# Full attention on two row tiles: 48 stack rows a head, stacks built on TensorE, no trip through DRAM

## The chip, the cores and the metric

The kernel runs on the 8 cores of one Trainium2 chip, the same program on each with its own inputs and no traffic between cores. The metric is the device time of the slowest core in microseconds (us). Four sequences of 512 tokens are given to four pairs of cores; a core returns 256 of its sequence's tokens, which are its "own" half.

## The reference

Four layers follow one another on `x` (4, 512, 256), with one conditioning vector and 64 context tokens a sequence; 16 heads of 16 channels everywhere.

```python
# layer 0                                   (sites self0, cross0, mlp0)
x = x + g * self_attn_in_windows_of_128(ln(x) * (1 + sc) + sh)
x = x + g * top16_cross_attn(ln(x) * (1 + sc) + sh, context)
x = x + g * swiglu(ln(x) * (1 + sc) + sh)
# layer 1                                   (cross1)
x = x + cross_attn(ada_ln(x), ada_ln(context))
# layers 2 and 3, alike                     (self2, cross2, mlp2; self3, cross3, mlp3)
q, k, v = split((ln(x) * (1 + sc) + sh) @ W_qkv + b_qkv)
a = softmax(einsum('bhqd,bhkd->bhqk', q, k) * 16 ** -0.5)   # all 512 x 512 scores of each head
x = x + g * (einsum('bhqk,bhkd->bqhd', a, v) @ W_proj + b_proj)
x = x + cross_attn(ln(x), context)
x = x + g * (gelu((ln(x) * (1 + sc) + sh) @ W1 + b1) @ W2 + b2)
```

The change is in the full self attention of layers 2 and 3. The weights of some layers are scaled up so far that scores must be exact nearly to fp32.

## The kernel before, in words

**Lanes, tiles, sites.** A core holds its whole sequence as two lanes of 256 tokens (`LANES`), each two tiles of 128 tokens (`TT`). Up to mlp2 both lanes are computed; in self3, cross3 and mlp3 (`ONE_LANE`) only the own lane asks queries, while keys and values are still made for both.

**Order of work.** `program_order` lists every piece of work with its parts (engine and cost from `COSTS`), what it needs, and what slots it takes: 8 PSUM banks of 512 fp32 columns, 8 probability buffers `pr`, 4 `pT` and so on. `Schedule.run` is a list planner: at each step it takes the part that can begin first and, among equals, the one with the longest way left plus the hand-set offsets `AHEAD`, `AHEAD_BY_STAGE`, `AHEAD_OF_ALL`. From it comes a fixed instruction order for each engine, and every engine runs its own in order, with semaphore waits. DMAs are all issued from SP's queue.

**Full attention (`kind == "full"`).** Scores are wanted at fp32 exactness from the one-pass fp32r products. Queries and keys are split into a high part (written by ScalarE, L1135) and a low part (VectorE, L1359), and each head gets a *stack* of contraction rows: in `Qs` 64 rows with high and low queries of its 16 channels, in `Ks` 64 rows with the fitting keys (`STACK = 4 * D`), and two more rows that carry the negated row maximum (high, low) against ones, `MR = STACK + 2`. All products use the full 128 rows, the rest being cleared. There are 12 *units* (`core_units`): lane and group of 4 heads, 8 in self2 and 4 in self3. For each unit:

- "maxima": 8 products of 128 x 512 (L1812, queries as weights), each into its own bank, and 8 VectorE reductions (L1486);
- "maxima rows": a transpose of the 128 x 8 maxima (L1820), two VectorE operations for high and low (L1495, L1498), a DMA to DRAM (L946), and after its landing a DMA from DRAM into two rows of `Qs` (L951);
- "core scores": 8 banks of two products of 128 x 256 (L1831, keys as weights, so the scores come out transposed), and 8 exponentials by ScalarE straight from PSUM (L1249);
- "core values": for each 128 keys four products of 32 columns on the four column tiles (L1845; each is two records in the trace), then a copy (`core o4`, L1190), two transposes (L1678) and the division (`core split`, L1509, L1512).

**Making the stacks.** Heads 0 to 7 (groups 0 and 1): "gather", products with 0/1 selectors `pick` (L1793), whose result ScalarE copies to `Qs` or `Ks` (L1258). Heads 8 to 15: SP stores the parts to DRAM ("store", L914, L918) and loads them in the stack's layout ("stack", L932, L935). "clear" writes the ones and zeros of the spare rows on GpSimd: for each site 4 times a memset of `Ks` and one of `Qs` (L1041, L1043), after mlp0 and mlp2.

**Memory.** An arena of two halves: `Qs` fills the first, `Ks` the second. The MLP's hidden values lie in the first half, and the high part of its split weights `wH` in the second. So the split of mlp2's and mlp3's weights (4 pieces each: ScalarE's copy L1227, then GpSimd's subtraction L1086) waits for the last core values of the site before.

Of the kernel before, what the change touches and what calls it, by code (L numbers as in the profile page):

```python
# [18 lines left out]
F32 = mybir.dt.float32  # L19
# [31 lines left out]
PIECES = GH * L // BANK  # L51
HP = GH // PIECES
PICKED = GROUPS // CH
# [147 lines left out]
def last_user_of_weights(site):  # L201
# [45 lines left out]
def cut(cost):  # L247
# [15 lines left out]
LANE_STAGES = ("stats", "norm", "bias", "turn in", "q", "k", "v", "store", "blocks", "raw", "scores", "select", "shift", "exp",  # L263
# [7 lines left out]
AHEAD_BY_STAGE = {"mods": {"early": 60, "late": -900}, "context turn": {"cross1": -300, "cross3": -300},  # L271
# [4 lines left out]
                  "weights": {"cross2": 16.7}, "selectors": {"cross0": 14.1}, "core split": {"cross3": -6.5},  # L276
                  "load": {"mlp0": 32.4}, "stack": {"cross3": -52}, "core o4": {"self0": -154.5}}
# [115 lines left out]
def program_order():  # L393
# [35 lines left out]
    for si, s in enumerate(SITES):  # L429
# [33 lines left out]
        for u in range(LANES):  # L463
# [44 lines left out]
            if kind == "full":  # L508
                for w in projected(si, u)[:-1]:
                    add(("store", si, u, w), f"store {w}", needs=[(w, si, u)])  # L510
                continue
# [1371 lines left out]
```

## Time and profile before

| | |
|---|---|
| time, median of 3 runs | 466.41 us (465.14 to 470.23) |
| the profiled execution | 468.68 us |
| its slowest core | core 5, span 467.0 us (cores: 457.0 to 467.0) |
| busy on that core | TensorE 388.6, VectorE 305.6, ScalarE 233.7, GpSimd 160.2 us |
| self2's units | about 221 to 298 us from the span's start |
| self3's units | about 374 to 414 us |

All rows are of core 5. "Span" runs from its first to its last instruction; 1.7 us of the execution's time lie outside. Granted clock: 1.00 is TensorE at 2.4 GHz, 0.50 at 1.2 GHz.

### The profile page before, as it was taken

The page shows a single profiled execution, that of the slowest core. Times are in us where ns is not written, and L with a number is a line of the kernel's source. Part 1 is how long each engine was busy: PE and PEld are TensorE (multiplying, and loading weights), DVE is VectorE, ACT ScalarE, POOL GpSimd, SP SyncE. Part 2 cuts the span into 40 slices and gives each one's busy share as a digit, 9 for nine tenths or more (in the row PEclk, how much of TensorE's full clock was granted, in tenths as well). Part 3 has the DMA queues.
Part 4 walks back from the last instruction along what each step waited for, and adds up shares of the span by engine and source line. Part 5 has one row for each costly group of instructions (what it writes and reads, how often), then busy time and mean ns, then how long its engine had stood idle before and what let it go on. Part 6 is the DMA issues. An engine that isn't in the chain of part 4 may idle for free.

```text
span 467.0 us, 8131 instructions; the slowest of 8 cores (457.0 to 467.0 us)
## 1 busy us (share of the span) xinstructions
PE 388.6 (83%) x2747; PEld 301.7 (65%) x2747; DVE 305.6 (65%) x963; ACT 233.7 (50%) x468; POOL 160.2 (34%) x193
## 2 busy tenths in 40 slices
PE   3999998129879998999679999977999959956767
PEld 3755776116669996779566766655898836535457
DVE  2288587998669647773977892585666598323534
ACT  1665946225554204947146757735642535762542
POOL 7032452468851017980000001372044900046030
PEclk9988888555888888999979999978999997995979
DMA  7998404000003005116800000030032740000000
GB/s 198 272 317 256 152 1 115 0 1 1 1 8 107 1 1 155 37 37 188 207 3 4 4 4 4 0 112 2 11 105 58 261 122 4 2 1 0 1 1 24
DMA packets 22933, 32.45 MB, mean 69 GB/s; under 512 B 1834, under 2 KB 18284, under 8 KB 22636
## 3 DMA queue, kind: packets, MB, share of 16 engines
q1 hardware_dynamic: 22892, 31.92, 23.3%
q8 instruction: 23, 0.38, 0.3%
q14 instruction: 18, 0.15, 0.1%
HBM read 28.67 MB, written 3.24 MB: 68 GB/s over the span
## 4 chain that ended last, share of the span: by engine, by line
PE 58%; DVE 16%; ACT 4%; issue 3%; POOL 2%; DMA 1%; DVEq 0%; POOLq 0%; ACTq 0%
PE pad L1743 9%; PE pad L1719 9%; PE pad L1831 6%; PE pad L1845 5%; PE pad L1582 5%; PE pad L1812 4%; PE pad L1670 3%; DVE rk L1312 3%; PE pad L1637 3%; DVE nm L1486 3%; PE pad L1648 3%; PE pad L1793 3%; PE pad L1678 2%; DVE ht L1335 2%; PE pad L1559 2%
## 5 line engine op out<-in xcount | busy, mean ns | idle before, releaser
L1249 ACT ACTIVATE pr<-pad 128x512 f32<-128x512 f32 x96 | 52.4, 602 | 38.5 <-PE pad L1831 38.1
L1486 DVE TENSOR_REDUCE nm<-pad 128x1 f32<-128x512 f32 x96 | 60.9, 679 | 10.3 <-PE pad L1812 10.1
L1086 POOL TENSOR_TENSOR wL<-wM,wH 128x1024 fp32r<-128x1024 f32 x14 | 33.2, 2375 | 72.7 <-ACT wH L1227 72.5
L1019 POOL TENSOR_SCALAR rstd<-mv 128x1 f32<-128x1 f32 x36 | 8.0, 221 | 145.8 <-DVE mv L1330 144.5
L1648 PE MATMUL pad<-ident,pr 128*128 128x128 f32 x176 | 29.7, 310 | 23.3 <-POOL pr L1080 18.3
L1831 PE MATMUL pad<-Qs,Ks 128*128 128x256 f32 x192 | 41.4, 311 | 1.8 <-DMA Qs<-maxima_rows 1.8
L1648 PEld LDWEIGHTS pad<-ident,pr 128*128 128x128 f32 x176 | 22.1, 156 | 32.0 <-issue 14.7
L1831 PEld LDWEIGHTS pad<-Qs,Ks 128*128 128x128 f32 x192 | 34.3, 202 | 12.9 <-DVE nm L1486 3.9
L1582 PE MATMUL pad<-hT,wA 128*128 128x256 f32 (+1 forms) x152 | 40.4, 426 | 1.7 <-issue 1.7
L1812 PE MATMUL pad<-Ks,Qs 128*128 128x512 f32 x96 | 40.0, 450 | 0.0
L1582 PEld LDWEIGHTS pad<-hT,wA 128*128 128x128 f32 x152 | 32.0, 228 | 8.5 <-issue 4.1
L1431 DVE TENSOR_REDUCE mx<-pad 128x8 f32<-128x512 f32 (+1 forms) x36 | 24.5, 681 | 18.8 <-PE pad L1637 18.2
L1179 ACT ACTIVATE pT<-pad 128x512 f32<-128x512 f32 x44 | 25.1, 595 | 19.8 <-PE pad L1648 19.7
L1210 ACT ACTIVATE act_out<-pad,bcol 128x256 f32<-128x256 f32 x40 | 17.7, 473 | 32.5 <-PE pad L1719 29.9
L1173 ACT ACTIVATE pr<-pr 128x512 f32<-128x512 f32 x44 | 26.9, 628 | 12.0 <-DVE pr L1436 11.7
L1845 PE MATMUL pad<-pr,vp 128*32 128x256 f32 x384 | 29.2, 393 | 1.3 <-ACT pr L1249 1.3
L1743 PE MATMUL pad<-wA,hT 128*128 128x256 f32 x96 | 27.1, 418 | 3.4 <-ACT hT L1195 2.2
L1335 DVE TENSOR_SCALAR ht<-x,mv,rstd 128x256 f32<-128x256 f32 x36 | 24.2, 678 | 7.1 <-POOL rstd L1022 6.9
L1436 DVE TENSOR_TENSOR pr<-pad,mx 128x512 f32<-128x512 f32 x36 | 24.9, 692 | 3.2
L1719 PE MATMUL pad<-hH,wL 128*128 128x256 f32 x112 | 25.7, 314 | 1.0 <-ACT hH L1101 1.0
L1101 ACT ACTIVATE hT<-pad,modT 128x256 f32<-128x256 f32 (+1 forms) x32 | 15.8, 551 | 20.0 <-PE pad L1559 17.7
L1719 PE MATMUL pad<-hL,wH 128*128 128x256 f32 x112 | 24.8, 306 | 0.2 <-DVE hL L1350 0.2
(146 smaller groups left out, 930.8 us busy)
## 6 DMA issues: line engine op xcount, KB each, us to landing
wM<-in_L_xcond_w_m SPq DMA_DIRECT2D x1, 2048.0 KB, 13.5
wM<-in_L_xcond_W_mlp SPq DMA_DIRECT2D x2, 1024.0 KB, 8.9
stack_keys<-k_parts SPq DMA_DIRECT2D x16, 128.0 KB, 3.5
Ks<-stack_keys SPq DMA_DIRECT2D x16, 128.0 KB, 3.1
wM<-in_L_xcond_fc_w SPq DMA_DIRECT2D x2, 1024.0 KB, 7.1
mod_early<-in_L_xcond_w_ada SPq DMA_DIRECT2D x1, 1792.0 KB, 15.3
Qs<-stack_queries SPq DMA_DIRECT2D x12, 128.0 KB, 3.0
wM<-in_L_xcond_w_m SPq DMA_DIRECT2D x1, 1024.0 KB, 15.8
```

Of the source, the lines that this page charges most:

```text
L1086: gp.tensor_tensor(wL[:, a_:b_], wM[:, a_:b_], wH[:, a_:b_].bitcast(F32), ALU.subtract) \
L1173: act.activation(pr[:, pr_slot[unit], :], pr[:, pr_slot[unit], :], ACT.Exp, scale=SCALE) \
L1249: act.activation(pr[:, pr_slot[who], :], whole(bank_of[who]), ACT.Exp, scale=SCALE) \
L1335: dve.tensor_scalar(hn[:, u, t, :], x[:, u, t, :], mv[:, u, t, 0:1], rstd[:, u, t:t + 1], ALU.subtract, ALU.mult).then_inc(vector.sem, vec ...
L1486: dve.tensor_reduce(nm[:, n % 2, e:e + 1], whole(bank_of[what, si, u, g, e]), AX.X, ALU.max, negate=True).then_inc(vector.sem, vector.mark ...
L1582: i = mm(cols(b, CH)[:, m, q_ts], weights[:, c, first + m * P:first + (m + 1) * P], hT[:, u, c, q_ts], start=(c == 0), stop=(c == CH - 1))
L1648: i = pe.transpose(whole(b)[:, j * P:(j + 1) * P], pr[:, pr_slot[unit], j * P:(j + 1) * P], ident[:, :])
L1719: i = mm(cols(b, 2)[:, j, :], w_[:, c, col:col + P], h_[:, u, c, :], start=(q == 0), stop=(q == len(terms) - 1))
L1743: i = mm(cols(b, TT)[:, 0, :], rows_, w_, start=(first and q == 0), stop=(what == "out" and q == len(terms) - 1))
L1812: mm(whole(b), Qs[:, g, j, u * L + t * P:u * L + (t + 1) * P], Ks[:, g, j, :], start=True, stop=True) \
L1831: i = mm(cols(b, HP)[:, j, :], Ks[:, g, part * HP + j, kt * P:(kt + 1) * P], Qs[:, g, part * HP + j, u * L:(u + 1) * L], start=True, stop= ...
L1845: i = mm(whole(b)[2 * D * j:2 * D * (j + 1), 0:L], vp[:, kt, GH * g + j, :], pr[:, slot, j % HP * L:(j % HP + 1) * L], start=(kt == 0), st ...
```

## The change

- A stack has 48 rows (`STACK = 3 * D`: the product low times low is left out) and 2 rows for the maximum. Two heads share the 128 partitions, at rows 0 and 64 (`SIDES`, `SIDE`), so `Qs` and `Ks` together fit in the arena's first half.
- "raw maxima" and "raw core" issue products in pairs, one on rows 0 to 47 (or 49) and one from row 64, each into its own bank; a pair takes two banks at once. There are as many products, reductions and exponentials as before.
- All 16 heads' stacks come from selecting products: 4 gathers for each lane and operand as before, now of 128 columns of weights. "store", "stack" and their DMAs go; "clear" goes. The ones come with the copy of the keys: ScalarE's Identity with the per-partition bias `max_rows`, which GpSimd makes at the start with three small additions.
- The maxima are split into high and low ahead of the transpose (VectorE, SBUF to SBUF, 128 x 8 each), the transposed 16 x 128 block is copied by ScalarE, and two DMAs go straight from SBUF to the rows of `Qs`.
- With `wH`'s half free, the weight split of mlp2 and mlp3 no longer waits for the core values; VectorE's first hidden values do.
- The columns of `vp` and `vc` beyond the first one of ones become zeros.
- `AHEAD`, `AHEAD_BY_STAGE` and `AHEAD_OF_ALL` have new values, so the order on every engine is planned anew, in all sites.

```diff
-PIECES = GH * L // BANK
-HP = GH // PIECES
-PICKED = GROUPS // CH
+SIDES = 2
+PAIRS = GH // SIDES
+SIDE = P // SIDES
+STACK = 3 * D
+MR = STACK + 2
...
-    "store q": (("sync", 1.0), ("DMA", 2.2)), "store k": (("sync", 1.9), ("DMA", 2.2)),
-    "stack": (("sync", 1.9), ("DMA", 2.2)), "selectors": (("pool", 4.5),),
-    "gather": (("tensor", 0.45), ("scalar", 0.55)), "clear": (("pool", 3.6),),
-    "maxima": (("tensor", 0.22), ("vector", 0.61)),
-    "maxima rows": (("tensor", 0.12), ("vector", 0.45), ("sync", 2.5), ("DMA", 2.2)),
-    "core scores": (("tensor", 0.22), ("scalar", 0.5)), "core values": (("tensor", 0.45),),
+    "selectors": (("pool", 4.5),), "gather": (("tensor", 0.47), ("scalar", 0.6)),
+    "raw maxima": (("tensor", 0.24),), "maxima": (("vector", 0.61),),
+    "maxima rows": (("vector", 0.3), ("tensor", 0.12), ("scalar", 0.25), ("sync", 0.9), ("DMA", 2.0)),
+    "raw core": (("tensor", 0.24),), "core scores": (("scalar", 0.5),), "core values": (("tensor", 0.45),),
...
-AHEAD = {"self0": (108.5, 97.1), "cross0": (-212.6, -12.7), "mlp0": (104, 84), "cross1": (62.8, 2.8),
-         "self2": (-79.2, -209.2), "cross2": (-442.3, -78.2), "mlp2": (-90, 37), "self3": (-437.1, 55.1),
-         "cross3": (53.4, -5.5), "mlp3": (21.7, 23.9)}
+AHEAD = {"self0": (63.2, 61.2), "cross0": (20, 0), "mlp0": (-20, -40), "cross1": (140, 80), "self2": (-504.6, -127),
+         "cross2": (-600, 344.7), "mlp2": (22.8, 118.3), "self3": (-100, 0), "mlp3": (0, 1163.4)}
...
-            free = last_core_values(si) or [("mods", 0, "early", 1)]
+            free = [] if last_core_values(si) else [("mods", 0, "early", 1)]
...
-                    add(who, f"up {kind}", needs=turned + [("weights", si, n - 1)],
+                    add(who, f"up {kind}", needs=turned + [("weights", si, n - 1)] + last_core_values(si),
...
-        Qs = in_arena("Qs", [P, GROUPS, GH, SEQ], F32R, 0)
-        Ks = in_arena("Ks", [P, GROUPS, GH, SEQ], F32R, 1)
+        Qs = in_arena("Qs", [P, GROUPS, LANES, PAIRS, L], F32R, 0)
+        Ks = in_arena("Ks", [P, GROUPS, PAIRS, SEQ], F32R, 0, lane_bytes)
...
-                    sp.dma_start(nm_dram[n % 2].rearrange("s (r q) -> r s q", q=P), nmT[:, n % 2]) \
-                        .then_inc(max_out.sem, max_out.mark((name, u, g)))
-                    sp.wait_ge(max_out.sem, max_out.at((name, u, g)))
...
+                    sp.wait_ge(scalar.sem, scalar.at(("maxima turned", name, u, g)))
+                    for r in range(SIDES):
+                        rows_ = slice(r * GH * TT, (r + 1) * GH * TT)
+                        sp.dma_start(Qs[r * SIDE + STACK:r * SIDE + MR, g, u].rearrange("s j q -> s (j q)").bitcast(F32),
+                                     nmT[rows_, n % 2, :]) \
+                            .then_inc(load_max[u][g].sem, load_max[u][g].mark((name, r)))
...
+                if what == "raw maxima":
+                    u, g, m = k
+                    j, t = divmod(m, TT)
+                    for r in range(SIDES):
+                        claim([bank_of["maxima", si, u, g, r, m]], (vector, ("maxima", name, u, g, r, m)))
...
+                    for r in range(SIDES):
+                        rs_ = slice(r * SIDE, r * SIDE + STACK)
+                        mm(whole(bank_of["maxima", si, u, g, r, m]), Qs[rs_, g, u, j, t * P:(t + 1) * P],
+                           Ks[rs_, g, j, :], start=True, stop=True) \
...
+                    for j in range(PAIRS):
+                        for r in range(SIDES):
+                            rs_ = slice(r * SIDE, r * SIDE + MR)
+                            i = mm(cols(bank_of["core scores", si, u, g, kt, r], PAIRS)[:, j, :],
+                                   Ks[rs_, g, j, kt * P:(kt + 1) * P], Qs[rs_, g, u, j, :],
+                                   start=True, stop=True)
```

## Rows read from the trace of the kernel before

**Rows 1.** The page, part 1: busy us, share of the span, instructions

```profile
PE 388.6 (83%) x2747; PEld 301.7 (65%) x2747; DVE 305.6 (65%) x963; ACT 233.7 (50%) x468; POOL 160.2 (34%) x193
```

**Rows 2.** Stages: window, us, busy us (instructions) per engine, granted clock, DMA share, GB/s

```profile
226.00:237.00 11.00, 4.93 (x24) 3.11 (x22) 9.66 (x19) 0.52 (x2) 0.00 (x0) 0.83 0.65 134
237.00:285.00 48.00, 47.90 (x409) 33.45 (x409) 37.70 (x81) 33.16 (x65) 2.85 (x5) 0.97 0.01 4
...
374.00:416.00 42.00, 33.24 (x248) 20.35 (x247) 24.16 (x48) 23.95 (x44) 1.71 (x2) 0.92 0.12 32
```

**Rows 3.** Timeline inside self2's units: start, us, engine, line, operation, releaser

```profile
244.81 0.28 SPq L946 DMA_DIRECT2D maxima_rows<-nmT  x1
...
248.42 0.64 PE L1845 MATMUL pad<-pr,vp 128*32 128x256 f32 x8
...
248.99 0.50 PE L1831 MATMUL pad<-Qs,Ks 128*128 128x256 f32 x2
...
252.31 0.40 PE L1812 MATMUL pad<-Ks,Qs 128*128 128x512 f32 x1
...
252.54 0.40 PE L1831 MATMUL pad<-Qs,Ks 128*128 128x256 f32 x2
...
252.78 0.40 PE L1812 MATMUL pad<-Ks,Qs 128*128 128x512 f32 x1
...
280.43 0.26 SPq L946 DMA_DIRECT2D maxima_rows<-nmT  x1
```

**Rows 4.** Groups by line and shape, window 220 to 285: count, busy us, mean ns, idle before

```profile
L1678 PE MATMUL pad<-ident,O 128*128 128x128 f32 x12 | 2.4, 282 | 0.1
...
L1486 DVE TENSOR_REDUCE nm<-pad 128x1 f32<-128x512 f32 x64 | 40.3, 678 | 6.1 <-PE pad L1812 6.1
...
L1495 DVE CAST nmT<-pad 8x128 fp32r<-8x128 f32 x8 | 2.2, 273 | 0.4 <-PE pad L1820 0.4
L1512 DVE TENSOR_TENSOR ht<-pad,rs 128x128 f32<-128x128 f32 x6 | 1.7, 291 | 0.2
L1509 DVE RECIPROCAL rs<-pad 128x8 f32<-128x8 f32 x6 | 1.2, 196 | 3.3 <-PE pad L1678 3.3
...
L1335 DVE TENSOR_SCALAR ht<-x,mv,rstd 128x256 f32<-128x256 f32 x2 | 0.8, 407 | 0.0
...
L1249 ACT ACTIVATE pr<-pad 128x512 f32<-128x512 f32 x56 | 30.3, 604 | 21.7 <-PE pad L1831 21.7
...
L1190 ACT ACTIVATE O<-pad 128x256 f32<-128x256 f32 x6 | 2.3, 385 | 2.3 <-PE pad L1845 2.2
```

**Rows 5.** Timeline in cross1: products on 128 rows, and on two tiles of 64

```profile
184.81 1.99 PE L1582 MATMUL pad<-hT,wA 128*128 128x256 f32 x8
...
187.93 1.14 PE L1637 MATMUL pad<-kc,qT 64*128 64x256 f32 x8 [0.69 <-ACT qT L1135]
```

**Rows 6.** The chain of waits: start, us, what

```profile
230.38 4.22 DMA maxima_rows<-nmT
...
234.62 2.21 DMA Qs<-maxima_rows
...
302.69 2.06 DVE x L1288
...
307.06 2.69 DVE ht L1335 x2
...
358.28 1.28 issue
359.56 1.81 POOL Qs L1043
...
363.29 1.98 DVE ht L1335
...
422.93 2.43 DVE ht L1335
```

**Rows 7.** A stage of cross0, columns as in the second group

```profile
72.00:130.00 58.00, 35.46 (x224) 23.72 (x224) 49.12 (x404) 26.01 (x51) 35.31 (x37) 0.65 0.07 18
```

More of the change, by code:

```diff
@@ L558, in program_order @@
                 for t in range(TT)][-ST:]
-        for g in range(GROUPS):
-            add(("clear", si, g), "clear", needs=free)
         if ("selectors", first_full) not in plan.parts:
@@ L565, in program_order @@
             for w in projected(si, u)[:-1]:
-                for j in range(0, HC, 2):
-                    who = ("gather", si, u, w, j)
+                for g in range(GROUPS):
+                    who = ("gather", si, u, w, g)
                     add(who, "gather", needs=[(w, si, u), ("selectors", first_full)] + free, takes=[("bank", who, 0)],
                         leaves=[("bank", who, 1)])
-            for g in range(PICKED, GROUPS):
-                add(("stack", si, u, g), "stack", needs=[("store", si, u, w) for w in projected(si, u)[:-1]] + free +
-                    ([("stack", si, u, g - 1)] if g > PICKED else []))
@@ L582, in program_order @@
                     needs.append(("maxima rows", si, *core_units(s)[n - 2]))
[L583 to L584 removed]
+                previous = raw
+                add(raw, "raw maxima", needs=needs, takes=[("bank", who, 0) for who in pair])
+                for who in pair:
+                    add(who, "maxima", needs=[raw], leaves=[("bank", who, 0)])
             who = ("maxima rows", si, u, g)
[L586 to L588 removed]
+            add(who, "maxima rows", needs=[("maxima", si, u, g, r, m) for r in range(SIDES)
+                                           for m in range(PAIRS * TT)] +
+                ([("maxima rows", si, *core_units(s)[n - 1])] if n else []), takes=[("bank", who, 1)],
+                leaves=[("bank", who, 2)])
@@ L589, in program_order @@
             for kt in range(ST):
-                pieces = [("core scores", si, u, g, e) for e in range(PIECES * kt, PIECES * (kt + 1))]
+                raw, pieces = ("raw core", si, u, g, kt), [("core scores", si, u, g, kt, r) for r in range(SIDES)]
+                add(raw, "raw core", needs=[("maxima rows", si, u, g)] + ([scored] if scored else []),
+                    takes=[("bank", who, 0) for who in pieces])
+                scored = raw
                 for who in pieces:
-                    add(who, "core scores", needs=[("maxima rows", si, u, g)] + ([(scored, 0)] if scored else []),
-                        takes=[("bank", who, 0), ("pr", who, 0)], leaves=[("bank", who, 1)])
-                    scored = who
+                    add(who, "core scores", needs=[raw], takes=[("pr", who, 0)], leaves=[("bank", who, 0)])
@@ L707, in build @@
         mask = sb("mask", [P, HC])
+        max_rows = sb("max_rows", [P, 1])
         row_mask = sb("row_mask", [P, HR])
@@ L980, in _ @@
             gp.wait_ge(pool.sem, pool.at("mask"))
+            rows_of_maxima = [r * SIDE + STACK + low for r in range(SIDES) for low in range(2)]
+            gp.tensor_tensor(max_rows[:, :], ident[:, rows_of_maxima[0]:rows_of_maxima[0] + 1],
+                             ident[:, rows_of_maxima[1]:rows_of_maxima[1] + 1], ALU.add) \
+                .then_inc(pool.sem, pool.mark("max rows 2"))
+            for n, r in enumerate(rows_of_maxima[2:], 3):
+                gp.wait_ge(pool.sem, pool.at(f"max rows {n - 1}"))
+                gp.tensor_tensor(max_rows[:, :], max_rows[:, :], ident[:, r:r + 1], ALU.add) \
+                    .then_inc(pool.sem, pool.mark(f"max rows {n}"))
             for j in range(ROUND):
@@ new lines, in _ @@
+                    claim([b], (scalar, ("gathered", name, u, w, g)))
+                    pe.wait_ge(pool.sem, pool.all_of(("pick", *which, j) for which, copies in picks.items()
+                                                     for j in copies))
+                    pe.wait_ge(scalar.sem, scalar.at(("high", name, u, w, c)))
+                    pe.wait_ge(vector.sem, vector.at(("low", name, u, w, c)))
+                    for j in range(PAIRS):
+                        hs = slice(first + SIDES * j, first + SIDES * (j + 1))
+                        for low in range(2):
+                            i = mm(cols(b, PAIRS)[:, j, :],
+                                   pick[:, pick_of[w, low], hs].rearrange("p h r d -> p (h r d)"),
+                                   parts[w][:, low, c, ts].bitcast(F32R), start=(low == 0), stop=(low == 1))
```

246 lines of the change are left out of this document (90 added, 156 removed), and 9 rows, old and new, of the table AHEAD_BY_STAGE.

## The prediction, made before the changed kernel was run

> **What bounds the kernel now.** I read the page's busy shares, then the stages, then the timeline and the groups inside the full attention, then the chain. TensorE is busy 388.6 us of 467.0, VectorE 305.6 [rows 1]. The reader should see three things in the stages. From 237 to 285 us, inside self2's units, TensorE is busy 47.90 of 48 us at a clock of 0.97, and VectorE 37.70: here TensorE sets the pace. From 226 to 237 it is busy 4.93 of 11 us, with DMA at 0.65: here it waits. In self3's units, 374 to 416, nobody is full (33.24, 24.16, 23.95 of 42) [rows 2], so latencies count. The pace: the first DMA of a unit's maxima stands at 244.81 and, five units on, at 280.43, so 7.1 us a unit [rows 3].
>
> What fills these 7.1 us on TensorE: one product of L1812 and two of L1831 begin every 0.47 us (252.31 to 252.78), eight times a unit: 3.8. A block of values begins at 248.42 and the next product at 248.99: 0.57, four times: 2.3 [rows 3]. Two transposes of L1678 (2.4 us for 6 units) and the one of L1820, like one of them, make 0.6 [rows 4]. Sum 6.7, and the rest of 7.1 is other work. VectorE: eight reductions at 40.3/64 = 0.63 make 5.0; L1495 and its twin L1498 0.27 each; L1509 and L1512 0.20 and 0.29: together 6.1. ScalarE: eight exponentials at 30.3/56 = 0.54 make 4.3, L1190 0.39: 4.7 [rows 4].
>
> **The change, part by part.**
>
> *Two row tiles.* The trace has such pairs: in cross1, 8 records on tiles of 64 rows (4 pairs) take 1.14 us, and 8 records of the same 256 columns on 128 rows take 1.99 us [rows 5]. Taking one record's own 0.40 [rows 3] from each, a pair follows a pair after 0.25 and a single record the one before it after 0.23: two tiles run in the time of one. That is fp32; the stacks' products are fp32r, one record each, and no row shows these in pairs. Bounds for the 3.8 us of a unit: 1.9 if they overlap as the fp32 ones do, 3.8 if not at all. I take 1.9, since the nearest row has the same tiles and loads. TensorE then needs 1.9 + 2.3 + 0.6 = 4.8.
>
> *Changes of tiling.* Before, maxima, scores and transposes shared one tiling and only the values differed; now transposes and gathers differ from the scores as well, about two more changes each way in a unit. What one costs shows after the values: the first products of L1831 last 0.50 instead of 0.40, so 0.1 [rows 3], and I double that for the draining ahead of it as the upper bound. Four a unit add 0.4 to 0.8: TensorE 5.2 to 5.6. The Trainium skill ("TensorEngine Tiling (Array Packing)", Key Properties) says that a change of tiling mode drains the engine; the 0.50 row agrees. By that rule the gain of the pairs shrinks but does not vanish, as the sum just made has it.
>
> *Who is late next: VectorE.* Its 5.0 of reductions stay. High and low are now two operations on 128 x 8 from SBUF, nearest in size to L1509 at 0.20, against 2 x 0.27: 5.9 in all. ScalarE gets the copy of 16 x 128, nearest L1190's 0.39: 5.1. That copy waits for TensorE's turn, with exponentials queued behind it; as the turn needs only the two small operations, the wait should be some 0.3, and the order can put it after exponentials that are ready. A pair takes two of 8 banks at once, with one held for the values; so neither VectorE nor ScalarE is fed without gaps. I take 6.3 a unit, with 5.9 and 7.1 as ends.
>
> *Self2's units, first 221 to last 298.* Pace, six intervals of 0.8: 5. The first maxima's trip, 4.22 us to DRAM and 2.21 back [rows 6], was slow beside 134 GB/s of stack and weight traffic; now one DMA of about 2.2 and no stacks to wait for: 4, TensorE's idle time there being 6 [rows 2]. After the last unit's maxima the scores had TensorE shared with cross2; they follow closer now: 2. Sum 11, from 5 (pace unchanged) to 16.
>
> *Self3's front.* The clears stand on GpSimd between the statistics and rstd: 1.28 of "issue" (the memset at L1041 and its neighbour), 1.81 at L1043, and a VectorE operation of 1.98 [rows 6] that elsewhere takes 0.41 [rows 4]. Of this sum, 4.6, TensorE's own projections hide a little: 4. In self2 they lie beside cross1's work on TensorE and VectorE, where no row of the chain names them: 0.
>
> *Self3's four units.* 374 to 414. Four intervals at 6.3 for about 7.1: 3; and 1.4 + 0.3 less in the maxima's path, at the start and again where the last unit trails: 2. Sum 5, from 2 to 8.
>
> *Weight splits.* GpSimd's subtractions stand beside VectorE's SBUF work of cross2 and cross3: 2.06 for one operation, 2.69 for two, 2.43 for one [rows 6], each 0.41 by itself [rows 4], so 1.6 + 1.9 + 2.0 = 5.5 on the chain. Moved into the attention, they lie beside reductions from PSUM. But there VectorE's new 128 x 8 operations read SBUF and may be held up as these are, by up to 2 us; and ScalarE's copies of weights enter its queue ahead of exponentials, for which the next scores' banks wait. Removed 5.5, given back 1.5: 4, from 0 to 8 (more such pieces lie outside the chain now).
>
> *At nothing:* stores and stacks on SP (22 and 28 DMAs by the code, hidden but for the wait counted above; without them SP's queue is free for the maxima); the gathers (as many products; twice the columns of weights, under the neighbouring product); the bias of the keys' copy (ScalarE is free while projections fill TensorE, at most 1); `max_rows` and the memsets of `vp` (GpSimd's start, at most 1).
>
> *The new plan order.* It touches all sites, also the 205 us ahead of self2, where nothing else changes. No row prices it; the nearest is TensorE's idle time, 78 us of the span [rows 1], and a tenth of it, 8, is my bound either way. I take 0.
>
> **Sum:** 11 + 4 + 5 + 4 = 24 from 468.7, so 444.7 for the profiled execution, which is 2.3 above the median of the runs: 442.4.
>
> **The rivals.**
>
> *The pairs don't overlap in fp32r* (the change doesn't do what it says), or TensorE waits for two banks so often that 7.1 us a unit stays. For: no fp32r row; 8 banks for two streams of pairs. Against: [rows 5]. Then the pace's 5 + 3 and the 2 of the tail go: 24 - 10 = 14, so 452. The Trainium skill ("TensorE: Matmul & The Clock Gate", LDWEIGHTS) has weight loads cost by columns, not rows; were the loads of two tiles to follow one another, the scores' short products would gain nothing, which is half of this rival.
>
> *The new order costs elsewhere.* Half of the gain is lost in cross2, mlp2 or the first layers, as one lane waits behind the other: 24 - 8 = 16 at the upper bound, so 450.
>
> *All goes well:* 5.9 a unit, both tails closed, splits without collisions: 16 + 4 + 8 + 8 = 36, so 430.
>
> *The clock falls, and the kernel is slower.* With less to do, TensorE may be granted 1.2 GHz in the units. Its 5.5 us a unit would become up to 11, 3.9 above today's 7.1, for 12 units +47; less the 16 that other parts give: +31, so 497. In cross0 TensorE was busy 35.46 of 58 us and the clock stood at 0.65 [rows 7]; in self3's units it was busy 33.24 of 42 at 0.92 [rows 2]. I expect 5.5 of 6.3 us, 87%, well above both. It decides only if a unit's idle time comes to that of cross0; a site hit in part gives 470 and more.
>
> **How the numbers follow.** The forecast, 436 to 448: 0.52. Pairs without gain, around 452: 0.15. Order costs, around 450 and up to 458: 0.15. All well, around 430: 0.10. Clock or an order much worse, above 462: 0.06; nothing to be seen: 0.02. The predicted time is the likeliest case's, 442.5. The range 428 to 457 takes in the unknown costs and all but the last two cases and the edges. About 1% (4.7 us) is what a measurement of this kernel can tell from no change: faster 0.89, same 0.05, slower 0.06.
>
> **What would show each step.** Pairs of L1812's successor should begin within some 0.05 us of each other, and two banks of scores every 0.25 us or so; units every 6.3 us, with VectorE's reductions back to back and TensorE idle between them. TensorE's busy time falls by some 20 us. The wait between the maxima's turn and the first scores shrinks to 2 to 3 us. Self3's statistics are followed by rstd within 1 us. L1086's successor runs in the attention, and no VectorE operation of cross2 or cross3 takes 2 us. The prediction would be wrong if a unit stays at 7 us, if the clock in the units drops under 0.8, or if the stages ahead of 205 us move by more than 3 us.

## The result, and the profile after

The changed kernel takes 476.7 us (median of 9 runs, 474.9 to 498.3) where the kernel before takes 467.4 (10 runs on the same chips): a ratio of 1.021, with a 95% interval of 1.015 to 1.027. I had forecast 442.5, a ratio of 0.95. It is slower, by the rival to which I gave 0.06: the clock falls. How long it stays down differs much among the eight cores:

```profile
core 0: 469.5 us, clock 0.827
...
core 2: 475.0 us, clock 0.819
core 3: 460.1 us, clock 0.850
...
core 5: 459.5 us, clock 0.852
```

The page, parts 1 and 2 of the slowest core (2); in the last line each digit is the granted clock of a fortieth of the span, in tenths:

```profile
PE 404.6 (85%) x2747; PEld 291.8 (61%) x2747; DVE 298.1 (63%) x963; ACT 235.8 (50%) x480; POOL 132.7 (28%) x181
PEclk9988888666868889989965555798999996897979
```

Against [rows 1], TensorE has the same 2747 matrix products and is busy 16 us more, where I expected 20 less. The fives, a slice of 12 us each, are the 22nd to the 25th, from 249 to 297 us. Stages of core 2, as in [rows 2] (window, us, busy us and instructions by engine, granted clock, DMA share, GB/s):

```profile
232.00:240.00 8.00, 7.49 (x44) 4.79 (x42) 7.58 (x15) 3.42 (x8) 0.00 (x0) 1.00 0.01 3
240.00:250.00 10.00, 7.94 (x49) 3.74 (x47) 8.78 (x20) 4.14 (x9) 0.00 (x0) 0.53 0.01 2
250.00:270.00 20.00, 19.84 (x122) 8.80 (x118) 11.51 (x24) 9.39 (x20) 0.00 (x0) 0.50 0.01 2
270.00:290.00 20.00, 20.00 (x121) 8.99 (x114) 11.61 (x24) 9.56 (x21) 0.00 (x0) 0.50 0.01 2
290.00:303.00 13.00, 12.24 (x83) 5.81 (x81) 8.21 (x20) 6.10 (x13) 0.26 (x2) 0.76 0.01 3
...
72.00:130.00 58.00, 37.40 (x236) 25.59 (x236) 52.66 (x416) 28.67 (x56) 39.46 (x42) 0.70 0.02 8
```

Read the middle lines with care. TensorE is busy 19.84 and 20.00 of 20 us and still granted 0.50, that is 1.2 of 2.4 GHz. It is not idle and slow in turn, as in cross0 (last line; [rows 7]): it is full, at half speed. VectorE is busy 11.5 of 20 us, since its maxima arrive slowly. On core 5, the fastest, the same stretch comes back at about 263:

```profile
238.00:250.00 12.00, 9.88 (x55) 4.80 (x57) 9.90 (x22) 4.76 (x10) 0.00 (x0) 0.53 0.00 1
250.00:268.00 18.00, 17.67 (x127) 8.17 (x123) 12.05 (x25) 9.76 (x21) 0.00 (x0) 0.65 0.01 2
268.00:275.00 7.00, 6.55 (x71) 3.34 (x70) 6.44 (x15) 5.38 (x13) 0.00 (x0) 1.00 0.02 4
```

What happened ahead of the fall, on core 5 (timeline of TensorE; start, us, line, shapes, and in brackets the idle time before and what ended it):

```profile
237.58 0.28 PE L1780 MATMUL pad<-ident,nm_parts 128*16 128x128 f32 x1
238.30 1.34 PE L1772 MATMUL pad<-Ks,Qs 48*128 48x512 f32 x4 [0.45 <-ACT nmT L1220]
240.91 0.80 PE L1794 MATMUL pad<-Qs,Ks 50*128 50x256 f32 x4 [1.27 <-DMA Qs<-nmT]
242.21 0.37 PE L1780 MATMUL pad<-ident,nm_parts 128*16 128x128 f32 x1 [0.50 <-DVE nm_parts L1458]
```

And the stretches on both sides of the fall, columns as above:

```profile
236.00:238.80 2.80, 2.35 (x15) 1.45 (x15) 2.77 (x7) 0.79 (x3) 0.00 (x0) 1.00 0.00 0
238.80:250.00 11.20, 9.38 (x53) 4.58 (x55) 9.10 (x20) 4.60 (x9) 0.00 (x0) 0.50 0.01 1
```

L1780 turns the first unit's maxima; 3.33 us later the first scores start. That is the short trip I forecast (before, the DMA out alone took 4.22 us and the one back 2.21 [rows 6]). During this trip the clock falls, as it fell during the long one before. Idle time alone does not explain it: here the fall comes at 238.8, while the second unit's maxima run, with 0.45 us of idle TensorE since the turn and the 1.27 us still to come. Before, on the same core, it came in an idle stretch of 3.77 us that ended at 234.21. What brings the clock down in the busier stretch is not shown. In the kernel before it then stood at one half for 3 to 7 us on every core; here for 51, 41, 55, 21, 41, 24, 55 and 55 us on cores 0 to 7. What follows the fall is different: pairs of products on 48 and 50 rows.

### The profile page after: what moved, and what is told of

The parts are those of the page before. It is cut to its first block, busy times and chain, and to the rows that moved or that the text cites. A ratio compares the mean times of both kernels' runs of the same rounds, so it can differ in the third digit from the quotient of the medians.

```text
span 475.0 us, 8105 instructions; the slowest of 8 cores (459.5 to 475.0 us)
## 1 busy us (share of the span) xinstructions
PE 404.6 (85%) x2747; PEld 291.8 (61%) x2747; DVE 298.1 (63%) x963; ACT 235.8 (50%) x480; POOL 132.7 (28%) x181
## 4 chain that ended last, share of the span: by engine, by line
PE 71%; DVE 20%; ACT 3%; issue 3%; DMA 1%; POOL 1%; SPq 0%; DVEq 0%; ACTq 0%; POOLq 0%
PE pad L1704 12%; PE pad L1680 9%; PE pad L1811 7%; PE pad L1543 6%; DVE rk L1273 5%; PE pad L1794 4%; PE pad L1772 4%; PE pad L1609 4%; PE pad L1631 3%; DVE nm L1446 3%; DVE top L1268 3%; PE pad L1757 3%; PE pad L1639 3%; PE pad L1533 2%; PE pad L1520 2%
## 5 line engine op out<-in xcount | busy, mean ns | idle before, releaser
L1196 ACT ACTIVATE pr<-pad 128x512 f32<-128x512 f32 x96 | 50.9, 602 | 38.2 <-PE pad L1794 38.0
L1811 PE MATMUL pad<-pr,vp 128*32 128x256 f32 x384 | 41.1, 521 | 1.0 <-ACT pr L1196 0.9
L1543 PE MATMUL pad<-hT,wA 128*128 128x256 f32 (+1 forms) x152 | 38.9, 411 | 1.4 <-issue 1.4
L1543 PEld LDWEIGHTS pad<-hT,wA 128*128 128x128 f32 x152 | 30.7, 220 | 7.5 <-issue 3.6
L1704 PE MATMUL pad<-wA,hT 128*128 128x256 f32 x96 | 31.6, 465 | 3.0 <-ACT hT L1144 2.0
L1772 PE MATMUL pad<-Ks,Qs 48*128 48x512 f32 x96 | 30.1, 634 | 3.7 <-DVE nm L1446 3.1
L1794 PE MATMUL pad<-Qs,Ks 50*128 50x256 f32 x192 | 29.3, 404 | 4.4 <-DMA Qs<-nmT 3.3
L1392 DVE TENSOR_REDUCE mx<-pad 128x8 f32<-128x512 f32 (+1 forms) x36 | 24.5, 681 | 13.5 <-PE pad L1598 13.1
L1794 PEld LDWEIGHTS pad<-Qs,Ks 50*128 50x128 f32 x192 | 21.8, 261 | 17.7 <-DVE nm L1446 7.4
L1128 ACT ACTIVATE pT<-pad 128x512 f32<-128x512 f32 x44 | 25.8, 594 | 11.9 <-PE pad L1609 11.8
L1296 DVE TENSOR_SCALAR ht<-x,mv,rstd 128x256 f32<-128x256 f32 x36 | 21.1, 591 | 12.0 <-POOL rstd L984 11.9
L1704 PEld LDWEIGHTS pad<-wA,hT 128*128 128x128 f32 x96 | 19.9, 227 | 9.5 <-ACT hT L1144 3.5
```

The costliest lines, as they stand in the source:

```text
L1128: act.activation(pT[:, pT_slot[unit]].rearrange("p a b -> p (a b)"), whole(bank_of["probs", *unit]), ACT.Copy) \
L1196: act.activation(pr[:, pr_slot[who], :], whole(bank_of[who]), ACT.Exp, scale=SCALE) \
L1543: i = mm(cols(b, CH)[:, m, q_ts], weights[:, c, first + m * P:first + (m + 1) * P], hT[:, u, c, q_ts], start=(c == 0), stop=(c == CH - 1))
L1704: i = mm(cols(b, TT)[:, 0, :], rows_, w_, start=(first and q == 0), stop=(what == "out" and q == len(terms) - 1))
L1772: mm(whole(bank_of["maxima", si, u, g, r, m]), Qs[rs_, g, u, j, t * P:(t + 1) * P], Ks[rs_, g, j, :], start=True, stop=True) \
L1794: i = mm(cols(bank_of["core scores", si, u, g, kt, r], PAIRS)[:, j, :], Ks[rs_, g, j, kt * P:(kt + 1) * P], Qs[rs_, g, u, j, :], start=Tru ...
```

## The experiments

Chips and cores differ in one thing that no kernel changes: some cores stand at a clock of 0.8 for most of the time from 21 to about 183 us, others at 1.0, and this moves a span by about 10 us. So each group of kernels ran on one chip beside the kernel before, and I compare like cores. My theory after the first look: the few rows of the paired products keep TensorE at 1.2 GHz once it is there. Rivals: the new plan order costs the time (self2's first reduction starts at 228 to 232 us where it started at 220 to 223 on six cores before); or pairs as such do it, whatever their rows.

### First chip (kernel before 466.2 us, 13 runs)

**e1_rows64**: both paired products read the whole 64 rows of their tile; the added rows hold zeros (in `Ks` two of them hold the ones, which meet zeros of `Qs` in the maxima).

```diff
-                        rs_ = slice(r * SIDE, r * SIDE + STACK)   # maxima, 48 rows
+                        rs_ = slice(r * SIDE, (r + 1) * SIDE)
-                            rs_ = slice(r * SIDE, r * SIDE + MR)  # scores, 50 rows
+                            rs_ = slice(r * SIDE, (r + 1) * SIDE)
```

> The changed kernel with its paired products taken over 64 rows of each tile instead of 48 (maxima) and 50 (scores); the rows added are zeros, so the results are the same and so is every instruction's place. Theory 1 (the clock: in self2's units TensorE is granted 1.2 GHz from about 239 us on, because what it does there counts as too little, and narrow row tiles are part of that): the clock comes back some 10 to 30 us sooner on the slow cores, 465 to 472 us. Rival (rows of a tile don't matter to the clock, or the loss is the new order's): 475 to 478 us, the clock as in the changed kernel.

457.3 us (8 runs). The clock stands at one half for 7 to 10 us in self2's units, on all eight cores. So adding rows of zeros, more work by the letter, takes 20 us off the 476.7 of the other chips. (The two kernels on one chip follow below, as c1 and c2.)

**e2_full**: one product of 512 columns on the whole array ahead of each pair of maxima, into a bank that the pair overwrites.

```diff
+                    mm(whole(bank_of["maxima", si, u, g, 0, m]),
+                       Qs[:, g, u, j, t * P:(t + 1) * P], Ks[:, g, j, :], start=True, stop=True)
```

> The changed kernel with one more product on the whole array, 128 rows, 512 columns, ahead of each pair of maxima and into the same bank, which the pair then overwrites: 48 idle products, 4 a unit. Theory 1 (the clock): TensorE is granted 2.4 GHz again within some 7 us of 239 as before the change, self2's units take 55 to 60 us instead of 65 to 72 on the slow cores, and the whole takes 455 to 464 us in spite of the added work. Rival (the loss lies in TensorE's work or in the order): 48 times 0.21 to 0.43 us are added on top, 478 to 492 us.

483.4 us, ratio 1.027 [1.021, 1.033]. It did not bring the clock back on cores 0 to 3 (55 us at one half), and did after 17 us on cores 4 to 7. Core 0, from the fall to the return:

```profile
228.00:284.00 56.00, 55.79 (x274) 24.41 (x274) 27.30 (x54) 21.39 (x45) 0.00 (x0) 0.51 0.00 1
284.00:300.00 16.00, 14.77 (x134) 7.84 (x133) 11.11 (x28) 9.37 (x20) 1.59 (x5) 1.00 0.01 3
```

By its time alone e2 lies in its rival's range (478 to 492 us); it speaks against my expectation that full products as such bring the clock back in some 7 us. Full products mixed in between pairs of 48 rows are not the same as pairs of 64 rows, and why they are not stays open.

**e3_gap**: 14 products of 512 columns on the whole array between a site's first maxima and its first scores; 48 and 50 rows kept.

```diff
                     if kt == 0:
+                        if (u, g) == core_units(s)[0]:
+                            for _ in range(14):
+                                mm(whole(bank_of["core scores", si, u, g, kt, 0]), Ks[:, g, 0, 0:P],
+                                   Ks[:, g, 0, :], start=True, stop=True)
                         pe.wait_ge(load_max[u][g].sem, load_max[u][g].at((name, SIDES - 1)))
```

> The changed kernel with 14 products of 512 columns on the whole array between a site's first maxima and its first scores, where TensorE waits for the DMA of the maxima (3 to 6 us; twice, once in self2 and once in self3). Theory 1a (the wait there is what lets the clock fall, and a higher clock then keeps itself): no fall at 239 us, 452 to 462 us. Theory 1b (the work of the units themselves is too little to hold the clock): the fall comes 3 to 10 us later and stays, 470 to 478 us.

458.2 us, ratio 0.982 [0.976, 0.987]: 18 us off by waste alone. Core 6, the filled wait and the units behind it; the last two lines are of core 5:

```profile
228.00:231.40 3.40, 3.12 (x7) 2.48 (x8) 3.27 (x9) 0.00 (x0) 0.00 (x0) 0.50 0.00 1
228.28 4.91 PE L1791 MATMUL pad<-Ks 128*128 128x512 f32 x14 [0.75 <-DVE nm L1446]
233.12 0.50 PE L1798 MATMUL pad<-Qs,Ks 50*128 50x256 f32 x4
...
240.00:265.00 25.00, 23.64 (x233) 11.71 (x232) 21.81 (x48) 18.11 (x40) 0.00 (x0) 1.00 0.01 3
...
250.00:254.00 4.00, 3.26 (x34) 1.95 (x30) 3.21 (x7) 2.68 (x6) 0.00 (x0) 0.99 0.02 6
254.00:257.00 3.00, 3.00 (x28) 1.36 (x24) 2.34 (x6) 1.92 (x4) 0.00 (x0) 0.50 0.00 0
```

I had expected no fall at all if the wait is what lets the clock fall. It fell on all eight cores, on six of them ahead of the first filling product (on core 6 at 228.0, the product at 228.28), and came back after 3 to 7 us. So the filling brings the clock back rather than keeps it up, and the 18 us come in spite of the first scores now starting 7.4 us behind the turn. The line from 240 us is the units with 48 and 50 rows at a clock of 1.00: such pairs mostly keep a full clock that they find (on core 5 it fell once more, for 3 us). A lost one they got back only after 21 to 55 us on the cores of the changed kernel.

**e4_oldorder**: the changed kernel with the three tables of offsets of the kernel before.

```diff
-AHEAD = {"self0": (63.2, 61.2), "cross0": (20, 0), "mlp0": (-20, -40), "cross1": (140, 80), ...
+AHEAD = {"self0": (108.5, 97.1), "cross0": (-212.6, -12.7), "mlp0": (104, 84), "cross1": (62.8, 2.8), ...
```

> The changed kernel with the three tables of offsets of the kernel before. The planner then orders all sites anew. If the new offsets cost the 8 to 10 us by which self2's first maxima came later (229 to 231 us against 220 to 223): they come at 220 to 224, and with the clock falling as in the changed kernel the whole takes 464 to 470 us. If the new offsets are needed by the new stages: 478 to 490 us. The clock theory alone expects a fall in self2's units in this order too, of a length that differs by core.

465.2 us, ratio 0.998 [0.995, 1.002]. Less time at one half in self2 (10 to 24 us on seven cores, 51 on one), more in self3 (31 us on seven cores against 14). This mixed the order with the clock, so it had to be run again with the clock out of the way.

### Second chip (before 460.6 us, 7 runs)

All three remedies were combined here, and the rows split: e6 = e1 + e3, e7 = e1 + e4, e9 = e3 + e4; e8 has 64 rows in the maxima alone.

> Both remedies at once: 64 rows of each row tile in the paired products, and 14 full-array products in the gap ahead of a site's first scores. One cause (the clock falls in the gap and does not come back in the units): the two share most of their gain, so about 450 us (447 to 455), since with the gap filled there is little for the 64 rows to bring back. Two separate causes (the row count costs in itself all through the units, the gap once a site): the gains of 20 and 18 us add, 440 us or less. The remedy of the gap only delays the fall when the tiles have few rows: then 64 rows show less 1.2 GHz than the gap alone, and the time is 450 as well, with a shorter dip in self3.

> 64 rows and the offsets of the kernel before in the planner. If the new order costs its 8 to 10 us ahead of self2's first reduction in its own right: about 448 us, 8 to 10 below the 457.3 of the 64 rows alone, and self2's first reduction at 220 to 223 us. If the older offsets only moved the fall of the clock (they brought 11 us at 48 rows): 457, no change, with the early gain given back in the sites behind self2 whose offsets were made for other stages.

> 64 rows only in the maxima's products (of the 96 instructions a site, 512 columns each); the scores' products keep 50 rows. If the few rows of any pair keep the clock from coming back and the scores (half the pairs' time) suffice for that: 470 to 477 us. If it is enough that the maxima load the array well (they come first after the gap): 457 to 460 us, clock back within 10 us on all cores. In between, as a matter of degree: 465, and some cores with 20 us or more at 1.2 GHz.

> The gap filled (14 products) and the offsets of the kernel before, 48 and 50 rows kept. With the gap's clock out of the way the order's own price shows: if it is 8 to 10 us, about 449 us against 458.2 with the new offsets; if the older order helped at 48 rows only through the clock, 458. If filling the gap works at one place of the order only (self3 had 31 us at 1.2 GHz under the older offsets), self3's fall stays and the time is 460 or more.

Measured: e6 448.7 us, 0.976 [0.971, 0.981]; e7 442.5, 0.963 [0.958, 0.969]; e8 451.7, 0.981 [0.972, 0.990]; e9 447.0, 0.972 [0.967, 0.977]. Three readings. Rows and gap share one cause: together (0.976) they give little over either alone (0.981 by the medians for e1, 0.982 for e3). The maxima's rows alone do most of it: e8 has at most 14 us at one half on any core. And the older order is faster than the new one even when the clock is well, e7 against e6 and e1.

### Third chip (before 464.7 us, 11 runs)

e11 = e7 + gap. e12 = e7, with the weights' splits waiting for the last core values again:

```diff
-            free = [] if last_core_values(si) else [("mods", 0, "early", 1)]
+            free = last_core_values(si) or [("mods", 0, "early", 1)]
```

e13 = e1 with the older offsets of the four sites ahead of self2; e14 = e1 with the older offsets by stage.

> 64 rows, the older offsets and the gap filled: the candidate for the fastest. With 64 rows and the older offsets the ratio to before was 0.963; filling the gap as well gave 0.976 against 0.981 with the new offsets. If it adds as much here: 0.958. If the product rows already bring the clock back in time and the 14 products (0.25 us each) only lie in a wait that has 4 us to spare: 0.963, the same. If they delay the first scores of a site: 0.967.

> 64 rows and the older offsets, and the splits of mlp2's and mlp3's weights wait again for the last core values, as before. My term for moving them was 4 us: the ratio to before rises from 0.963 to 0.972. If the splits were hidden behind the end of the site anyway, or took as much from VectorE in the units (POOL beside it) as they gave: 0.963.

> 64 rows, the new offsets, but the four sites ahead of self2 (self0, cross0, mlp0, cross1) have their older offsets by site. 64 rows alone stood at 0.981 with the new offsets and 0.963 with all the older ones. If the offsets by site ahead of self2 carry it, this gives 0.968 or less; if it is the offsets by stage (values of output, exponentials, keys) or those of the later sites, 0.978 or more.

> 64 rows, the new offsets by site, but the offsets by stage of the kernel before. If the table by stage (o4 at -1645, exp at 45 where it stood at -1049) delays the small attention's ends in the first sites: 0.968 or less. If the sites' own offsets do: 0.978 or more. If both this and the one before give half each (0.972), the cost is in the plan as a whole and not in one table.

Measured: 450.1, 456.3, 462.9 and 484.5 us; the ratios' intervals are wide here (e11 0.972 [0.953, 0.992]; e12 0.970 [0.951, 0.990]; e13 0.983 [0.965, 1.002]). By like cores it is plain. Cores whose mean clock is 0.90 or more have median spans of 438.2 us in e11 (32 of them), 445.5 in e12 (36), 453.4 in e13 (22) and, from 0.89 on, 470.6 in e14 (40); in the kernel before 453.2 (56). So the early splits are worth 7.3 us there, and 4.0 on the slower cores (451.8 against 447.9). (e11 has the filled wait besides; against e7 and c4, which lack it like e12, the full-clock cores give 7.5 and 6.8.) Neither half of the older tables helps the new ones: mixed, they cost 12 and 29 us against the 441.7 of e1. The tables are one solution each, and no single offset carries the new order's price. The gap's filling adds nothing to e7 (438.2 against 438.0 there): no gain is left to see, although the clock now never falls in self2's units on seven of eight cores. The 14 products did not fit into the wait, as I had reckoned: on core 0 of e11 the first scores start 5.9 us behind the turn, on core 5 of c4 3.3.

### Fourth chip (before 460.8 us, 7 runs): the two by two table

> The changed kernel again, on the same chip as the next three. Ratio to before 1.02 as first measured, if what keeps the clock down is the kernel's. If the long stretches at 1.2 GHz belonged to the chips on which it ran so far: 0.98 here.

> 64 rows alone, on the same chip: 0.98, and self2's 64 reductions from first to last in 49 to 51 us on every core, where the changed kernel takes 54 to 67.

> The older offsets alone, on the same chip: 0.998 as before. If rows and order are independent, the ratio of this to the changed kernel (0.978) is that of both remedies to 64 rows alone; if the order acts mostly through the clock, the second of these is much nearer to 1.

> Both, on the same chip: 0.963 (about 442 us where before takes 460, 449 where it takes 466). Against 64 rows alone, 4 to 8 us less: the order's own price.

Measured: c1 469.4 us, 1.025 [1.007, 1.043]; c2 455.9, by the medians 0.989 of before (445.4 in the one run in which no core's mean clock was under 0.919); c3 467.9; c4 444.5, 0.966 [0.958, 0.974]. By the medians c3 is at 1.015 of before, not at the 0.998 that I expected: with 48 and 50 rows the older order takes 1.5 us off here, where e4 seemed to take 11. c1 against c2, core 5 of both, at a clock near 1.0 ahead of self2. First c1, the changed kernel, then c2, 64 rows:

```profile
228.00:240.00 12.00, 11.47 (x70) 5.16 (x72) 9.14 (x20) 6.24 (x13) 0.00 (x0) 0.50 0.00 1
240.00:265.00 25.00, 24.84 (x150) 11.04 (x142) 14.51 (x30) 11.84 (x25) 0.00 (x0) 0.50 0.01 2
```

```profile
228.00:240.00 12.00, 10.75 (x84) 5.48 (x86) 10.64 (x23) 7.51 (x16) 0.00 (x0) 0.80 0.01 3
240.00:265.00 25.00, 24.38 (x237) 11.78 (x236) 21.48 (x47) 17.57 (x39) 0.00 (x0) 1.00 0.01 3
```

On this one chip the 64 rows take 13.5 us off the median, and 20.8 off the span of core 5 (460.9 and 440.1). The number of rows is the whole difference between these kernels; TensorE is as busy in both (24.84 and 24.38 of 25), and completes 150 products in one and 237 in the other. The groups of the same 25 us say what each product cost (busy us, mean ns), first c1, then c2:

```profile
L1446 DVE TENSOR_REDUCE nm<-pad 128x1 f32<-128x512 f32 x20 | 12.8, 684 | 5.7 <-PE pad L1772 5.7
L1811 PE MATMUL pad<-pr,vp 128*32 128x256 f32 x80 | 10.8, 633 | 0.0
L1794 PE MATMUL pad<-Qs,Ks 50*128 50x256 f32 x44 | 7.8, 463 | 0.2 <-DVE nm L1446 0.2
L1772 PE MATMUL pad<-Ks,Qs 48*128 48x512 f32 x18 | 6.6, 754 | 0.0
```

```profile
L1446 DVE TENSOR_REDUCE nm<-pad 128x1 f32<-128x512 f32 x31 | 19.5, 682 | 2.3 <-PE pad L1772 2.3
L1811 PE MATMUL pad<-pr,vp 128*32 128x256 f32 x128 | 10.2, 391 | 0.2 <-ACT pr L1196 0.2
L1772 PE MATMUL pad<-Ks,Qs 64*128 64x512 f32 x32 | 7.6, 480 | 0.0
L1794 PE MATMUL pad<-Qs,Ks 64*128 64x256 f32 x56 | 6.4, 306 | 0.6 <-DVE ht L1473 0.4
```

The order: cores with a mean clock of 0.90 or more have a median span of 440.7 us in c2 (36) and 438.7 in c4 (30), so its own price is 2 to 3 us there (441.7 and 438.0 in e1 and e7). On cores at 0.8 until 183 us it is about 6: 454.1 in c2, 453.6 in e1, against 447.9 in e11 and 446.8 in c4 (two cores only). I had expected 4 to 8.

### The first chip again (before 467.6 us, 7 runs): which product, and how many rows

> 64 rows only in the scores' products, 48 in the maxima's. The maxima alone at 64 rows gave a ratio of 0.981 and 10 to 14 us at 1.2 GHz, as good as both. If only the maxima matter (they come first after the wait): 1.02, as the changed kernel, and 20 us or more at 1.2 GHz on most cores. If it is the load of both together: about 0.98, and at most 14 us.

> 56 rows in both. If the clock's return is a matter of the rows in use by degrees: between, 1.00, with 10 to 30 us at 1.2 GHz on the cores. If 48 to 50 is just short of what brings it back: 0.98, as with 64.

Measured: e15 470.2 us, e16 470.8; but in e16's profiled execution four cores stood at 0.8 until 305 us, a disturbance of their own, and its other four have spans of 454.6 to 456.9, near e1's 453.6 at the same clock. The other runs of e16 and three of e15's have such cores too (mean clocks of 0.80 to 0.82, spans of 466 to 473), so the two medians say nothing of the rows. The traces do: it is a matter of degree. e15 has 20 to 24 us at one half on seven cores and 10 on one, so the scores' rows alone also help, less than the maxima's. Most of the study in one table, from the profiled execution of each kernel: us at 1.2 GHz in self2's units on cores 0 to 7, and the time from the first to the last of the 64 reductions.

| kernel | rows of maxima, scores | us at 1.2 GHz by core | 64 reductions, us |
|---|---|---|---|
| before | 128, 128 | 7 on seven, 3 | 55 to 57 |
| changed | 48, 50 | 51 41 55 21 41 24 55 55 | 54 to 67 |
| c1 (the same) | 48, 50 | 41 41 21 24 55 55 55 21 | 54 to 68 |
| c3, older order | 48, 50 | 41 41 24 51 51 51 24 10 | 51 to 66 |
| e15 | 48, 64 | 20 10 20 20 24 20 20 24 | 51 to 56 |
| e16 | 56, 56 | 10 14 24 14 24 14 14 14 | 51 to 58 |
| e8 | 64, 50 | 14 14 14 10 10 14 14 14 | 51 to 52 |
| c2 | 64, 64 | 7 3 3 10 7 7 7 10 | 49 to 51 |
| e3, gap filled | 48, 50 | 7 7 3 3 3 7 3 3 | 51 to 52 |
| e11, both and older order | 64, 64 | 0 on seven, 3 | 49 to 51 |

In c1 to c3, where TensorE stands at 1.2 GHz for 3 us, the reductions take 49 us; for 10 us, 51; for 21, 54; for 41, 62; for 55, 67 to 68. Each us at half clock costs about a third of a us. (In e16 cores 2 to 5 were at 0.8 besides.)

## Why the prediction was wrong, step by step

**The step that failed: "The clock falls" was priced at 0.06.** The mechanism and its price were there; what was wrong is what it was made to hang on: how busy TensorE is. I wrote that it "decides only if a unit's idle time comes to that of cross0", and set 87% busy against the 61% of cross0, "well above both". The traces show a TensorE busy 20.00 of 20 us at 0.50, so my comparison of busy shares told nothing here. What the runs showed in its place is that the clock's return depends on the rows of the paired products: 21 to 55 us at one half with 48 and 50 rows, 3 to 10 with 64, and some 20 us of the kernel's time between them. Two mistakes are in this. I took the fall from the stretch of the units, when before it already happened in the wait ahead of them (0.83 from 226 to 237 us [rows 2]), a wait that the change shortened but kept (and the fall of core 5 came after only 0.45 us of idle in it). And I did not ask what brings the clock back: before, products on 128 rows followed; now pairs with 96 and 100 of 128 rows in use follow. The price per unit was right: I had "up to 11" us of TensorE a unit at half clock; c1 makes 20 reductions in 25 us, and a unit has eight, so 10.0 us, where c2's 31 make it 6.5. Core 2 of the changed kernel stands at one half for 55 us, 5.5 units at 3.5 us more: 19 us, and e1 took 20 off. "A site hit in part gives 470 and more" is what came.

The Trainium skill ("TensorE: Matmul & The Clock Gate", Why this matters for your kernels) tells one to keep gaps out from between bursts of products, since a gap brings the clock to half. e11 agrees: with the wait filled the clock did not fall on seven of eight cores, where it fell on all eight of e7. e3's 18 us bear out the advice and not the reason, as the clock fell ahead of the filling on six cores. The same page has a busy TensorE return to the full clock (Part 1, The HAM clock gate); core 2's 250 to 290 us differ from that, and the measurement decides.

**The new plan order at 0, bounds ±8:** it costs 2 to 3 us on cores at full clock and about 6 on the others (e1 and c2 against e7 and c4), within the bound. At 48 and 50 rows its price isn't separated from the clock's: 11 us by e4 against the changed kernel of other chips, 1.5 by c3 against c1 on one.

**The pairs overlap in full, but every change of tiling costs.** TensorE's timeline in c2 at full clock (core 5), one stretch where the groups stand between others and one where they follow one another:

```profile
245.31 0.50 PE L1794 MATMUL pad<-Qs,Ks 64*128 64x256 f32 x4
245.74 0.64 PE L1811 MATMUL pad<-pr,vp 128*32 128x256 f32 x8
...
247.55 0.50 PE L1772 MATMUL pad<-Ks,Qs 64*128 64x512 f32 x2
247.88 0.40 PE L1794 MATMUL pad<-Qs,Ks 64*128 64x256 f32 x4
248.12 0.39 PE L1772 MATMUL pad<-Ks,Qs 64*128 64x512 f32 x2
248.44 0.28 PE L1780 MATMUL pad<-ident,nm_parts 128*16 128x128 f32 x1
```

And before (core 5), single products of 128 rows with values ahead of them or behind:

```profile
247.76 0.50 PE L1812 MATMUL pad<-Ks,Qs 128*128 128x512 f32 x1
248.09 0.40 PE L1831 MATMUL pad<-Qs,Ks 128*128 128x256 f32 x2
...
249.42 1.50 PE L1845 MATMUL pad<-pr,vp 128*32 128x256 f32 x24
```

In c2 four products of 256 columns need 0.24 us from 247.88, the price of two before (252.54 to 252.78 [rows 3]). A pair of 512 columns needs 0.33 (247.55 to 247.88) with values ahead of it, and so did one product before in the same place (247.76 to 248.09). A group of scores with another tiling on both sides needs 0.43 (245.31 to 245.74), and so did two products before (248.99 [rows 3] to 249.42). So a pair costs what a single product cost in the same company: 0.24 among its like, and 0.1 more for each side on which the tiling changes. The overlap and the lower of my two prices for a change, 0.1, were right. What I had wrong is the 3.8 us before: it takes every group as one among its like. By the distances from start to start between the third and the eighth turn (core 5 of each), maxima and scores took 4.4 us a unit before and 3.3 in c4, 1.1 less and not 1.9. The changes of tiling rose from about 5 a unit to 10.6, where I had four more. The rule of the Trainium skill ("TensorEngine Tiling (Array Packing)", Key Properties) that a change of tiling drains the engine agrees with 0.43 against 0.24. TensorE stays full, at 24.38 of 25 us in c2, and VectorE, at 21.48, is not yet the late one as I had it.

**The rest, with the clock restored.** What the change is worth without its accident is to be read from c4 (64 rows, older order), whose 444.5 us are 0.966 of before. Its core 5 beside core 2 of before, both at 1.0 ahead of self2, on different chips, us:

| from, to | before | c4 | difference | forecast |
|---|---|---|---|---|
| start to self2's first reduction | 212.4 | 215.7 | +3.3 | 0 |
| first to last reduction of self2 | 55.5 | 50.4 | -5.1 | -9 |
| to the last addition to x of self2 | 26.6 | 22.4 | -4.2 | -2 |
| to that of mlp2 | 52.9 | 47.6 | -5.3 | part of the -4 of the splits |
| to self3's first reduction | 16.0 | 14.1 | -1.9 | -4 |
| self3's reductions | 24.8 | 25.8 | +1.0 | -3 |
| to the last addition of self3 | 22.1 | 17.4 | -4.7 | -2 |
| to the end | 46.6 | 44.0 | -2.6 | part of the -4 of the splits |
| span | 457.0 | 437.5 | -19.5 | -24 |

(1) *Pace of self2's units:* 5 forecast, from 7.1 to 6.3 us a unit. The turns of the maxima, third to eighth, stand at 233.51 and 269.40 before (7.2 a unit) and at 235.93 and 268.74 in c4 (6.6): 0.6 in six intervals is 3.7. (2) *The first maxima's trip:* as short as forecast, and worth nothing that shows. From the first unit's turn to the third's it is 13.4 us before (220.15 to 233.51) and 13.3 in c4 (222.61 to 235.93), whose clock stands at one half for 7 of them; in e11 the filled wait and its full clock make it 12.7. Before, the half clock lay for the most part over a TensorE that waited; in c4 it lies over work. That this took the 4 us is argued and not shown. (3) *The tail of 2* came as 4. (4) *Self3:* I had 4 for the clears and 3 for the pace; a gain of 1.9 and a loss of 1.0 came. There the clock stands at one half for 10 to 14 us in the 64-row kernels, where it was 7 before. (5) *The splits:* 4 forecast, 7.3 measured on cores at full clock, 4.0 on the others (e12). The collision with VectorE is as I read it, but it has moved rather than gone. Group of the statistics' last operation, window 285 to 345, before (core 2) and c4 (core 5):

```profile
L1335 DVE TENSOR_SCALAR ht<-x,mv,rstd 128x256 f32<-128x256 f32 x8 | 7.0, 883 | 0.5 <-POOL rstd L1022 0.5
```

```profile
L1297 DVE TENSOR_SCALAR ht<-x,mv,rstd 128x256 f32<-128x256 f32 x10 | 4.1, 410 | 2.3 <-POOL rstd L985 2.1
```

And in c4 from 195 to 215 us, ahead of self2, the splits now stand beside self2's own statistics:

```profile
L1036 POOL TENSOR_TENSOR wL<-wM,wH 128x1024 fp32r<-128x1024 f32 x2 | 4.9, 2434 | 0.1
L1297 DVE TENSOR_SCALAR ht<-x,mv,rstd 128x256 f32<-128x256 f32 x3 | 3.2, 1082 | 0.8 <-POOL rstd L985 0.8
```

That is why self2 begins 3.3 us later: in e12, where the splits wait, its first reduction starts at 211 to 213 us on five cores. I had looked for such a collision only inside the attention.

So with the clock restored this pair of cores misses the sum of 24 by 4 to 5 us, on the pace, the trip and self3. The pair flatters the change, since its two cores ran on different chips: on c4's own chip the median spans of the cores with a mean clock of 0.90 or more are 453.6 before and 438.7 in c4, 15 us apart, which misses it by 9. The sign is wrong through the clock alone: with 64 rows and the new order kept the ratio is 0.981 (e1).

## What to carry to other kernels

Where the profile shows TensorE busy at half clock, ask what it works on: pairs on all 64 rows of their tiles brought the clock back within 3 to 10 us here, pairs with 48 and 50 took 21 to 55 (10 on a few cores under the older order). Rows of zeros up to the tile's 64 cost nothing that shows and gave back 13 to 20 us; where the operands can't be widened, a block of products into a bank that is about to be overwritten, in the wait itself, gave back 18. Such products strewn among the pairs did not (e2). A wait made shorter is not a wait removed. And offsets of a plan are tuned for its stages: taken over in part, they cost 12 and 29 us.

The fastest version measured is the changed kernel with 64 rows and the older offsets (e7 and c4): 0.963 [0.958, 0.969] and 0.966 [0.958, 0.974] of the kernel before, 442.5 and 444.5 us.

## What the hardware showed that I had not expected

- TensorE busy 39.84 of 40 us at a granted 0.50, with pairs on 48 and 50 rows; the same program with 64 rows is at 1.00 within 3 to 10 us.
- The same program's cores differ in this: 21, 24, 41, 51 or 55 us, and spans of 459.5 to 475.0 us, with like instructions and data sizes. What picks the core's value is open.
- The clock fell on core 5 of the changed kernel after TensorE had been idle for 0.45 us since the turn, and stayed up on seven cores of e11 through idle times of 0.45 and 0.74 us with 64 rows. What decides it is open.
- One whole-array product ahead of each pair of maxima on 48 rows did not restore the clock on four cores (55 us), and did on the other four after 17. Open too.
- VectorE's 128 x 256 operation takes 0.41 us, and 0.88 and 1.08 on average in the two stretches where GpSimd's split of weights stands beside it.
